# Down projections of the first two token tiles with seven block products for eight

### Which function is being tuned?

```python
def _weight_quant(w):
    scale = 1.0 / jnp.clip(jnp.mean(jnp.abs(w)), 1e-05)
    wq = jnp.clip(jnp.round(w * scale), -1.0, 1.0) / scale
    return w + jax.lax.stop_gradient(wq - w)

def _act_quant(x):
    scale = 127.0 / jnp.clip(jnp.max(jnp.abs(x), axis=-1, keepdims=True), 1e-05)
    xq = jnp.clip(jnp.round(x * scale), -128.0, 127.0) / scale
    return x + jax.lax.stop_gradient(xq - x)

def _bitlinear(x, w):
    return jnp.einsum('bsi,oi->bso', _act_quant(x), _weight_quant(w))

# the network: 1024 -> 4096 -> 1024
gate = jax.nn.silu(_bitlinear(x, w_gate))
up = _bitlinear(x, w_up)
return _bitlinear(gate * up, w_down)

# the layer
xn = _layernorm(x, axis=-1)
s = _L0_attn_ref(xn, ...)      # latent attention, then windowed attention
g = _silu(_L0_ffn_ref(xn, ...))
x = x + s * g
```

### What does the change do?

For tiles 0 and 1 the down projection is cut into 2x2 blocks (128 outputs, 2048 inner features, 256 tokens), and the eight block products of each part become seven (Winograd's form). Each product is 16 matmuls of 256 tokens. GpSimd computes the four sums of weight blocks once, during tile 0, and stores them behind `qdn`. VectorE computes the four sums of activation blocks (`zt`, `zt4`) after the rounding. ScalarE copies four intermediate sums out of PSUM for each part, VectorE adds them (`dy`), and silu, product and addition (`dz`) come one part later. The weight slices of all down projections come in a ring of eight slices of 256 KB instead of two buffers of 1 MB, half of it on space of `xnf`; the gate and up ring goes from four buffers to three, and two buffers for the attention's result replace four. For tiles 1 and 2, half of the scalings `hz` move from the down projection before into the first eight steps of the next tile. Tiles 2 and 3 keep eight products.

```diff
@@ -492,16 +492,25 @@
             if t == 0 and i == 0:
                 for s in range(2):
-                    yield "ldn", 0, s, None
-                for s in range(2):
                     yield "lx", 0, s, None
+            if t == 0 and i % 3 == 0 and i < 12:
+                yield "da", 0, i // 3, None
+            if t == 0:
+                yield "dsum", 0, i, None
+            if t == 1 and i == 4:
+                for w in range(4):
+                    yield "ldn", 0, w, None
             if i:
                 yield "hv", t, i - 1, None
             if t == 1 and i < 8:
                 yield "hz", 0, 2 * i, None
                 yield "hz", 0, 2 * i + 1, None
+            if t > 1 and i < 8:
+                yield "hz", t - 1, 8 + i, None
             if t:
                 yield "hr", t - 1, i, None
+            if 0 < t <= SEVEN and i >= 8:
+                yield "zt", t - 1, i - 8, None
...
@@ -524,33 +533,112 @@
             if t and i == 15:
...
+                for q in range(8 if t <= SEVEN else 0):
+                    yield "zt4", t - 1, q, None
+                for w in range(28 * (t - 1) + 4, 28 * (t - 1) + 8):
+                    yield "ldn", 0, w, None
...
+SEVEN = 2
+DOWN_ORDER = [(4 * n + j, a) for n in range(NT) for j in range(4)
+              for a in ((0, 4, 5, 1, 6, 7, 3) if n < SEVEN else (0, 1, 2, 3))]
+DOWN_FIRST = [[x[0] for x in DOWN_ORDER].index(s) for s in range(4 * NT)]
...
+def slices_behind(s):
+
+    own = [w for w, x in enumerate(DOWN_ORDER) if x[0] == s]
+    behind = [DOWN_NEXT[w] for w in own if w in DOWN_NEXT]
+    return [w for w in behind if DOWN_ORDER[w][0] // 4 == s // 4 or DOWN_SLOTS[w][0] < 4 or s // 4 == NT - 2]
+
+
+def results_done(n, j, last):
+
+    yield "dz", n, j, None
+    yield from inputs_behind(n, j, last)
+
+
+def inputs_behind(n, j, last):
+
+    s = 4 * n + j + 2
+    yield "lx", s // 4, s % 4, None
+    if j < 2 or last:
+        yield "ls", s // 4, s % 4, None
+
+
+def down_seven(t, use):
+
+    n, last = t - 1, t == NT - 1
+
+    def scaled(a, b):
+        for q in range(a, b):
+            yield "hz", t, q, None
+        if last:
+            for q in range(a, b):
+                yield "hr", t, q, None
+
+    for j in range(4):
+        yield "dn", n, j, use()
+        if j == 0:
+            yield "ht", t, 0, None
+        yield "dm", n, j, None
+        for w in slices_behind(4 * n + j):
+            yield "ldn", 0, w, None
+        if j == 0:
+            yield "hb", t, 0, None
+        if j:
+            yield from results_done(n, j - 1, last)
+        yield "dy", n, j, None
+        if j < 3:
+            at = (0, 6, 11, 16) if last else (0, 3, 6, 8)
+            yield from scaled(at[j], at[j + 1])
+    yield from results_done(n, 3, last)
...
@@ -1643,25 +1736,57 @@
+    if what == "da":
+        wait_full(e, k, USE[("G", 0, 0)])
+        e.wait_ge(m["sst"], 16 * 16)
+        e.wait_ge(m["wsd0"], 16 * 16)
+        e.wait_ge(m["wsd1"], 16 * 16)
+        e.dma_start(out=k.dA[:, i * 8192:(i + 1) * 8192], in_=k.qdn[i, :, 0:8192]).then_inc(m["dal%d" % i], 16)
     if what == "ldn":
-        s = 4 * n + i
-        if s < 2:
-            wait_full(e, k, USE[("G", 0, 0)])
-            e.wait_ge(m["sst"], 16 * 16)
-            e.wait_ge(m["wsd0"], 16 * 16)
-            e.wait_ge(m["wsd1"], 16 * 16)
-        if s >= 2:
-            wait_full(e, k, USE[("dn", (s - 2) // 4, (s - 2) % 4)])
-        e.dma_start(out=k.dnw[:, (s % 2) * 8192:(s % 2) * 8192 + 8192], in_=k.qdn[i]
-                    ).then_inc(m["dl%d" % (s % 2)], 16)
+        s, a = DOWN_ORDER[i]
+        if i == 0:
+            e.wait_ge(m["dss0"], 16 * 8)
+            e.wait_ge(m["dss1"], 16 * 8)
+        slot, _, before = DOWN_SLOTS[i]
+        if slot > 3:
+            e.wait_ge(m["qz"], min(4 * (s // 4 + 3), 4 * NT))
+        if before is not None:
+            wait_down_slice(e, k, before)
+        e.dma_start(out=down_slice(k, i), in_=k.qdn[s % 4, :, a * 2048:(a + 1) * 2048]
+                    ).then_inc(m["dl%d" % slot], 16)
...
@@ -1697,29 +1822,62 @@
+    if what in ("dn", "dm") and n < SEVEN:
+        for c in range(4) if what == "dn" else range(4, 7):
+            down_product(e, k, n, i, c)
...
+def down_product(e, k, n, i, c):
+
+    m, s = k.sem, 4 * n + i
+    u = USE[("dn", n, i)]
+    w = DOWN_FIRST[s] + c
+    b11, b21, b22, t3 = ((k.z2, 16 * h, t0, TW) for h, t0 in ((0, 0), (1, 0), (1, 256), (0, 256)))
+    t1, t2, t4 = ((x, 0, 0, 256) for x in (k.t1, k.t2, k.z1[(n + 1) % 2]))
+    z, k0, t0, step = (b11, t1, t2, b21, t3, b22, t4)[c]
+    low, high, left = bank(k, u, 1)[:, 0:256], bank(k, u, 0)[:, 256:512], bank(k, u, 0)[:, 0:256]
+    out = (low, high, low, left, low, high, low)[c]
+    wait_down_load(e, k, w)
+    if c > 1:
+        e.wait_ge(m["dsn"], 4 * s + (0, 0, 1, 2, 3, 2, 4)[c])
+    for q in range(16):
+        if i == 0 and q % 2 == 0:
+            if c in (0, 3, 5):
+                e.wait_ge(m["hr"], 16 * n + q // 2 + (1 if c == 0 else 9))
+            else:
+                e.wait_ge(m["zt"], 32 * n + (24 + q // 2 + 1 if c == 6 else 3 * (q // 2) + {1: 1, 4: 2, 2: 3}[c]))
+        o = (k0 + q) * step + t0
+        mm = e.matmul(out, down_slice(k, w)[:, q * 128:(q + 1) * 128], z[:, o:o + 256],
+                      start=c < 2 and q == 0, stop=q == 15, skip_group_check=True)
+    if c == 6:
+        mm.then_inc(m["full%d" % slot_of(u)], 1)
+    else:
+        mm.then_inc(m["dp"], 1)
...
@@ -1846,14 +2004,58 @@
+        if i == 0 and n == 0:
+            e.wait_ge(m["dsd"], 16)
...
+    if what == "zt":
+        b11, b12, b21, b22 = (z_block(k, h, t0, i) for h, t0 in ((0, 0), (0, 1), (1, 0), (1, 1)))
+        t1, t2 = t_block(k.t1, i), t_block(k.t2, i)
+        if n == 0 and i == 0:
+            e.wait_ge(m["dss0"], 16 * 8)
+            e.wait_ge(m["dss1"], 16 * 8)
+        e.drain()
+        e.tensor_tensor(t1, b12, b11, ALU.subtract).then_inc(m["zt"], 1)
+        e.tensor_tensor(b12, b22, b12, ALU.subtract).then_inc(m["zt"], 1)
+        e.drain()
+        e.tensor_tensor(t2, b12, b11, ALU.add).then_inc(m["zt"], 1)
+    if what == "zt4":
+        if i == 0:
+            e.drain()
+            wait_full(e, k, USE[("U", n + 1, 15)])
+        e.tensor_tensor(t_block(k.z1[(n + 1) % 2], i), z_block(k, 1, 0, i), t_block(k.t2, i), ALU.subtract
+                        ).then_inc(m["zt"], 1)
+    if what == "dy":
+        s = 4 * n + i
+        y, td, u = k.gt[s % 2], k.td[n % 2], USE[("dn", n, i)]
+        e.wait_ge(m["dsn"], 4 * s + 4)
+        e.tensor_tensor(y[:, 768:1024], y[:, 768:1024], y[:, 512:768], ALU.add)
+        wait_full(e, k, u)
+        e.tensor_tensor(y[:, 0:TW], bank(k, u, 0), y[:, 0:TW], ALU.add)
+        e.drain()
+        e.tensor_tensor(y[:, 512:768], bank(k, u, 1)[:, 0:256], td[:, 0:256], ALU.mult
+                        ).then_inc(m["free%d" % slot_of(u)], 1)
+        e.tensor_tensor(y[:, 768:1024], y[:, 768:1024], td[:, 256:512], ALU.mult)
+        e.tensor_tensor(y[:, 0:TW], y[:, 0:TW], td[:, :], ALU.mult).then_inc(m["dyd"], 1)
+    if what == "dz":
+        s = 4 * n + i
+        y, sF, xF = k.gt[s % 2][:, :], s_pair(k, i), k.xF[:, (s % 2) * 1024:(s % 2) * 1024 + 1024]
+        e.wait_ge(m["sl%d" % i], 16 * (n + 1))
+        e.wait_ge(m["dsi"], s + 1)
+        e.tensor_tensor(sF, sF, y, ALU.mult)
+        e.wait_ge(m["xo%d" % (s % 2)], 16 * (s // 2 + 1))
+        e.drain()
+        e.tensor_tensor(xF, xF, sF, ALU.add).then_inc(m["fin"], 1)
...
@@ -1904,7 +2106,23 @@
+    if what in ("dn", "dm") and n < SEVEN:
+        s = 4 * n + i
+        y, u = k.gt[s % 2], USE[("dn", n, i)]
+        low, high = bank(k, u, 1)[:, 0:256], bank(k, u, 0)[:, 256:512]
+        if what == "dn":
+            if i < 2:
+                wait_free(e, k, USE[("U", n + 1, 14 + i)])
+            else:
+                e.wait_ge(m["fin"], s - 1)
+        for c, src, o in ((0, low, 0), (1, high, 512), (2, low, 256)) if what == "dn" else ((4, low, 768),):
+            e.wait_ge(m["dp"], products_done(s, c))
+            e.activation(y[:, o:o + 256], src, AF.Copy).then_inc(m["dsn"], 1)
+    if what == "dz":
+        y = k.gt[(4 * n + i) % 2][:, :]
+        e.wait_ge(m["dyd"], 4 * n + i + 1)
+        e.activation(y, y, AF.Silu).then_inc(m["dsi"], 1)
...
@@ -1930,11 +2150,47 @@
-        if n:
-            e.wait_ge(m["fin"], 4 * n + i - 3)
+        if 4 * n + i >= 2:
+            e.wait_ge(m["fin"], 4 * n + i - 1)
...
+def z_block(k, h, t0, q):
+
+    o = (16 * h + 2 * q) * TW
+    return k.z2[:, o:o + 2 * TW].rearrange("p (c n) -> p c n", c=2)[:, :, 256 * t0:256 * t0 + 256]
+
+
+def t_block(t, q):
+
+    return t[:, q * TW:(q + 1) * TW].rearrange("p (c n) -> p c n", c=2)
+
+
+def gpsimd_down_sum(e, k, j, c):
+
+    m = k.sem
+    a11, a12, a21, a22 = (k.dA[:, j * 8192 + a * 2048:j * 8192 + (a + 1) * 2048] for a in range(4))
+    s1, s2, s3, s4 = (k.dS[:, j % 2 * 8192 + a * 2048:j % 2 * 8192 + (a + 1) * 2048] for a in range(4))
+    if c == 0:
```

(169 more changed lines are left out.)

24 lines of the change are left out of this document (17 added, 7 removed), and 4 rows, old and new, of the table SEMS.

### What did one profiled run look like?

How to read it: one execution, slowest core, us unless ns; L and a number is a source line. 1 busy time by engine, 2 the same in 40 slices (tenths; PEclk the granted TensorE clock), 3 DMA queues, 4 the chain that set the end, 5 groups by cost and what they waited for, 6 DMA issues and landing times.

```text
span 2590.8 us, 41945 instructions; the slowest of 8 cores (2581.1 to 2590.8 us)
## 1 busy us (share of the span) xinstructions
PE 2502.4 (97%) x13948; PEld 1306.7 (50%) x13948; DVE 1717.6 (66%) x2042; ACT 1105.3 (43%) x1444; POOL 247.9 (10%) x227
## 2 busy tenths in 40 slices
PE   6998999999999999999999999999999999999999
PEld 2457644336764433477544334686444444444444
DVE  3565653565675368967854888777656886767665
ACT  2453443574354258733633777534423231321301
POOL 0024100003300000043000000340000000000000
PEclk8999999999999999999999999999999999999999
DMA  5435625434553543334265433334162224334124
GB/s 193 143 89 161 202 90 190 138 90 138 155 155 101 190 127 103 103 115 140 91 186 174 123 95 101 96 131 161 60 209 74 106 74 147 130 109 168 66 98 146
DMA packets 96928, 334.54 MB, mean 129 GB/s; under 512 B 14416, under 2 KB 27600, under 8 KB 83920
## 3 DMA queue, kind: packets, MB, share of 16 engines
q1 hardware_dynamic: 79152, 252.23, 31.4%
q0 software_dynamic: 11376, 41.42, 4.6%
q10 hardware_dynamic: 6192, 38.22, 4.4%
HBM read 273.10 MB, written 37.75 MB: 120 GB/s over the span
## 4 chain that ended last, share of the span: by engine, by line
PE 78%; DVE 8%; DVEq 6%; issue 4%; ACT 3%; DMA 2%; ACTq 0%; SPq 0%
PE ps L1697 15%; PE ps L993 11%; PE ps L932 11%; PE ps L1021 10%; PE ps L964 9%; PE ps L1095 8%; PE ps L1722 7%; PE ps L953 3%; PE ps L1031 2%; ACT P L1469 1%; DVEq L1851 1%; PE ps L978 1%; DVEq L1347 1%; DVEq L1359 1%; DVEq L1291 1%
## 5 line engine op out<-in xcount | busy, mean ns | idle before, releaser
L1697 PE MATMUL ps<-z,gu 128*128 128x512 f16 x2048 | 444.3, 379 | 3.2 <-DVE prod L1846 3.2
L1469 ACT ACTIVATE P<-ps,consts 128x1024 f32<-128x1024 f32 (+2 forms) x448 | 400.8, 945 | 69.8 <-PE ps L993 55.9
L993 PE MATMUL ps<-QA,K 64*64 64x512 f32 (+3 forms) x3968 | 365.9, 483 | 19.4 <-ACT P L1469 19.2
L1021 PE MATMUL ps<-P,V 64*64 64x512 f32 (+7 forms) x2880 | 357.5, 500 | 3.0 <-DVE QA L1256 2.3
L1697 PEld LDWEIGHTS ps<-z,gu 128*128 128x128 fp8e4 x2048 | 200.2, 98 | 246.3 <-issue 7.4
L1238 DVE TENSOR_TENSOR acc_t<-acc_t,P 128x1024 f32<-128x1024 f32 (+3 forms) x320 | 307.4, 961 | 16.2 <-ACT P L1469 0.5
L932 PE MATMUL ps<-X,wring 128*128 128x512 f32 x640 | 281.2, 598 | 8.8 <-ACT X L1414 8.8
L993 PEld LDWEIGHTS ps<-QA,K 64*64 64x64 f32 x3968 | 138.3, 132 | 233.1 <-issue 220.1
L1021 PEld LDWEIGHTS ps<-P,V 64*64 64x64 f32 (+1 forms) x2880 | 144.0, 134 | 189.7 <-issue 178.3
L964 PE MATMUL ps<-QA,wring 128*128 128x512 f32 x512 | 221.6, 593 | 0.0
L1095 PE MATMUL ps<-P,acc_t 128*128 128x256 f32 x864 | 202.8, 382 | 12.8 <-DVE P L1331 6.9
(11 more groups left out here) (188 smaller groups left out, 2821.8 us busy)
## 6 DMA issues: line engine op xcount, KB each, us to landing
wf<-wgu SPq DMA_DIRECT2D x128, 512.0 KB, 4.5
wring<-wsl SPq DMA_DIRECT2D x44, 1024.0 KB, 6.8
wring<-wsl ACTq DMA_DIRECT2D x36, 1024.0 KB, 5.8
wf<-wdn SPq DMA_DIRECT2D x64, 512.0 KB, 5.0
gu<-qgu SPq DMA_DIRECT2D x64, 512.0 KB, 3.3
QA<-rot SPq DMA_DIRECT2D x256, 64.0 KB, 2.0
dnw<-qdn SPq DMA_DIRECT2D x16, 1024.0 KB, 5.3
X<-xL SPq DMA_DIRECT2D x16, 512.0 KB, 10.7
```

Of the source, the lines that this page charges most:

```text
L993: mm = e.matmul(bank(k, u, h)[64 * a:64 * a + 64, q0:q0 + N], kt, q, start=True, stop=True)
L1021: mm = e.matmul(out[64 * h:64 * h + 64, q0:q0 + N], v, p_of(k, i)[rows, h * TW + q0:h * TW + q0 + N], start=i.opens and x == 0, stop=i.end ...
L1469: e.activation(queries(p_of(k, i), i), queries(slot(k, u), i), AF.Exp, bias=c_[:, 0:1], scale=0.125).then_inc(m["free%d" % slot_of(u)], 1)
L1697: mm = e.matmul(bank(k, u, b), k.gu[:, o:o + 128], z[:, kc * TW:(kc + 1) * TW], start=kc == 0, stop=kc == NC - 1)
```

### What were the times without the change?

| | |
|---|---|
| time, median of 3 runs | 2592.01 us (lowest 2589.33) |
| the profiled execution | 2592.37 us |
| its span (slowest core, number 6) | 2590.8 us |
| spans of all cores | 2581.1 to 2590.8 us |
| TensorE busy | 2502.4 us (97%) |
| TensorE weight loads | 1306.7 us (50%) |
| VectorE busy | 1717.6 us (66%) |
| ScalarE busy | 1105.3 us (43%) |
| GpSimd busy | 247.9 us (10%) |
| chain that ended last | PE 78%, DVE 8%, DVEq 6%, issue 4%, ACT 3%, DMA 2% |

### What was expected?

From 1902 us to the end TensorE was taken as the bound, so its savings should come off the end: 2592 - 12.5 (shorter down projections) + 3.5 (given back) = 2583 us, between 2575 and 2598 us.

### What happened to the run time?

New time over old: 1.0109, so slower.

The change made the kernel slower: 2619.07 us (median of 4 runs) against 2592.01 us. The ratio of the undisturbed runs is 1.0109, 95% interval [1.0079, 1.0138]. The profiled execution took 2619.0 us, its slowest core (number 3) 2617.5 us.

What follows compares the result with a forecast made beforehand.

Steps and rivals of the forecast that it cites:

- GpSimd's additions: During tile 0: 16 weight sums at 5.6 us, 89 us together, ending near 2015 us, before the first rounding near 2030 us.
- The gain: Down projections of tiles 0 and 1: seven products take 12.25 us instead of 13.81 us a part, 12.5 us off eight parts.
- the starts of products: Down projections of tiles 0 and 1: 56 starts of a product behind a semaphore, allowed 1 us.
- VectorE's activation sums: Second half of tiles 1 and 2: 24 sums, about 9 us, make 49 us in 47 us; up to 3 us per tile may show.
- ScalarE's copies: Down projections of tiles 0 and 1: copies out of PSUM have a whole product to finish in.
- The rival: Tile 0: GpSimd takes 8 us a sum, first rounding waits until about 2050 us; end near 2610 us; no separate chance.

### Why was the prediction wrong?

It forecast 2583 us, 9 us faster, between 2575 and 2598 us; the kernel took 2619 us, 27 us more than before. It gave 0.96 to a time within 2% of before, and 1.1% slower lies within that, but the direction and the range were wrong.

**The main cause, and the step that failed: GpSimd's additions were priced by their own length and put down as free.** The change has GpSimd add weight blocks 16 times while TensorE computes the first tile. The prediction asked only whether these sums would be ready before their space was needed. They were: each took 3.9 us, less than the 5.6 us assumed, and the last ended at 2030.3 us, later than the 2015 us forecast but ahead of the first rounding into that space at 2052.0 us. But while GpSimd adds, VectorE's instructions that read both operands from SBUF stand still (1215 to 1972 ns in the mean), and so do its roundings from SBUF to SBUF (694 to 2437 ns); those with an operand in PSUM keep their 1220 ns. One rounding that began 0.69 us into an addition of 4.29 us took 4.16 us. From the first gate matmul to the first matmuls of tile 1, VectorE's same 87 instructions grew from 82.0 to 121.7 us, and TensorE, which needs VectorE to empty PSUM and to round the next tile's input, was held up: the stretch took 144.5 us instead of 124.7 in the median of the cores. On the slowest core, where it grew by 22.8 us, TensorE waited 15.4 us for VectorE and lost 7.5 us to matmuls that ran slower. With GpSimd's additions left out, and every transfer kept, it took 124.7 us again on all eight cores; with the additions kept and the seven products taken out it still took 141.7 us. So the additions cost 19.8 of the 27 us (17.0 us where they stood alone), shown by taking them out and by leaving them alone in.

The Trainium skill, "SBUF — State Buffer", section "Who interferes with whom", has this rule: an instruction of VectorE with two inputs in SBUF contends with one of GpSimd that reads SBUF, and one with at most one such input, outside the two-port modes (in which it reads one operand through two ports), does not. The trace agrees: 1972 ns for the first kind, 1220 ns, unchanged, for the multiplication with one operand in PSUM (`gt<-ps,tg`). The rounding has one input in SBUF and was halted all the same. By this rule it would have to run in a two-port mode, which its 694 ns beside the addition's 1215 ns for as many elements fit but do not prove.

**The gain was sized rightly for the matmuls, and did not arrive.** It was to be 6.25 us for each of two down projections. With neither GpSimd's nor VectorE's sums the second one took 51.1 us instead of 57.4, 6.3 us less. In the changed kernel it took 56.2 us, and the first one 63.8 instead of 57.4. So 12.5 us of gain became a loss of 5.2. The prediction gave back 3.5 us in all: 1 us for the starts of products, the rest for VectorE's activation sums. On the slowest core the first down projection is 51.1 us of matmuls, 10.1 us of waits and 2.7 us by which the matmuls ran slower, together 63.8 us; the second is 51.1, 3.2 and 2.9 us, together 57.2. The waits are of three kinds:

- ScalarE's copies. The prediction said that they had a whole product to finish in. The first copy stands in its queue behind the last absolute value of the tile, which waits for VectorE's last multiplication. TensorE stood 3.2 us for it in each down projection. With the copies moved ahead, the second took 54.5 us instead of 57.0, but the first 68.4 instead of 65.7 (all without GpSimd's additions).
- VectorE's activation sums. The prediction priced them well (about 9 us for 24; they took 0.42 us each, 10.1 us), but looked for their cost in the steps of the tile, up to 3 us a tile. None showed there: with GpSimd quiet, the steps of tile 1 took 107.9 us with these sums and without them. They came due at the end of the tile, where the first products need them at once: a wait of 3.7 us in the first down projection.
- The slices of weights. The prediction did not look at them. Four of the eight places of the ring lie on space that is free only when the next tile's input has been rounded, and that is VectorE's work too. In the first down projection TensorE waited 3.2 us for such slices in the changed kernel (1.3 to 5.6 us over the cores), and 5.4 us on one core of the run with neither kind of sums. There the slices were asked for right behind the last rounding and landed 5.9 us later.

What most of these waits took was more than themselves. The rows of the changed kernel show the second down projection start again behind its wait for the copy at half clock:

```profile
2337.67 3.57 PE L1875 MATMUL ps<-t,dnw 128*128 128x256 f16 x16 [3.19 <-ACT gt L2120]
...
2337.60:2341.20 3.60, 3.53 (x17) 2.49 (x18) 3.35 (x8) 0.09 (x1) 0.00 (x0) 0.50 0.97 362
```

Sixteen matmuls took 3.57 us instead of 1.91, at a granted clock of 0.50, which is 1.2 GHz of 2.4. This is why TensorE's busy time stayed at 2502.8 us with less to multiply: what the seven products saved came back as slower matmuls. On the slowest core TensorE was busy for 107.8 us in the two down projections instead of 114.8, and for 131.4 us in the first stretch instead of 123.8.

**The rival named the right engine, with the wrong mechanism.** The way to the slower side was a rounding that waits until GpSimd is done, with 20 us lost there and an end near 2610 us, which lies outside the range given. No rounding waited for the sums to be complete. They cost 19.8 us nonetheless, through VectorE; that the two figures are so close is luck. What the trace showed of VectorE, 82 us busy of 124.7, looked like room. It was not: the same additions on VectorE itself, 36.7 us, made the stretch 12.5 us longer, though 82 + 36.7 us is less than 124.7. The load sits unevenly in the steps of the tile: on the core looked at, TensorE waited only in the last 32 us, after VectorE had been busy for some 14 of each 15 us for 60 us. On GpSimd the additions cost 7 us more than on VectorE: TensorE stood still for 14.5 us of the stretch instead of 9.1 (medians of eight cores), and its matmuls took 128.5 us instead of 127.3.

What stays open: whether the gain would arrive with weight slices that don't wait for the space of the next tile's input. Such a ring was not tried. That the late slices set the length of the first down projection in the run without sums is read from its waits, not shown by taking them away.

### What carries over to other kernels?

Work given to GpSimd is not free when it reads SBUF: look at what VectorE does at the same time, and price it as work for VectorE wherever VectorE's instructions take both operands from SBUF or copy and round within it (here 62.3 us of additions made VectorE's instructions 39.6 us longer). When TensorE is the bound and a change shortens its work, list what each new short product needs, in the order of the queues, at the place where VectorE is furthest behind; most waits of 3 us cost more than 3 us, since the matmuls behind them ran at half clock. In a program on many cores a gain must come on the slowest core: 6.3 us in one stretch vanished behind a spread of 6 us in another.

### What did the runs show of the hardware that was not expected?

- GpSimd's addition of two fp8 operands of 128x2048 took 3.8 to 4.3 us on the slowest core, mostly 3.8, which is 1.9 ns an element, where its f32 additions of 128x512 took 1.40 us, 2.7 ns an element.
- VectorE's additions of the same fp8 operands took 2.29 us, and its f16 additions of 128x512 0.42 us against 0.69 us for f32.
- Most waits of 3 to 5 us in TensorE were followed by matmuls at a granted clock of 0.50: 48 matmuls of 256 columns took 8.01 us behind a wait of 5.37 us. Not all were: behind the same wait of 3.19 us for ScalarE's copy, 16 matmuls took 3.57 us on core 3 of the changed kernel and 1.91 us, at a granted clock of 1.00, on its core 0. There the second down projection took 54.6 us, the shortest of the eight.
